# A two-layer quantised LoRA kernel: the first five steps reordered, and one addition per step moved from VectorE to GpSimd

### Which function is being tuned?

```python
lora_delta = lora_B @ lora_A * 0.5                       # 1024 x 1024, rank 64
cb = codebook / max(abs(codebook))
wg = (weight + lora_delta).reshape(O, I // 128, 128)
normalized = wg / scale                                  # scale = exp(scale_log)
thresholds = (cb[:-1] + cb[1:]) * 0.5
quantized = cb[searchsorted(thresholds, normalized)]
w = (quantized - normalized) + normalized                # kept in this order
w_eff = (w * scale).reshape(O, I) + lora_delta
x1 = x + x @ w_eff.T                                     # x: 8 x 256 x 1024
y = x1 + x1 @ W + (x1 @ A[idx]) @ Bm[idx]                # W: 1024 x 1024, rank 16
```

### Which lines change?

Loads, splits and the small products of the first steps are put in another order; the LoRA factor B is split in three pieces instead of two, VectorE takes five of the low splits instead of two, and the raw weights of steps 2 and 3 get a staging row of their own, so that they need not wait for a buffer. `accumulate(0)` runs all its products with the high part first. From the first step on `minus_norm` writes its result to SBUF. From step 5 on GpSimd does `plus_norm`, between `low_weff` and `normalise` in its list, and VectorE goes on with `count` meanwhile; its `dequantise` comes later in the list.

```diff
 # GpSimd
-            for p in range(1, STEPS + 1):
-                if p + 1 < STEPS:
-                    normalise(p + 1)
...
-                if p >= 2 and p - 2 < LAST:
-                    low_weff(p - 2)
...
+            def plus_norm(k):
+                d = quan[:, k % 3, :]
+                pool.wait_ge(passed, 2 * k + 1)
+                g.tensor_tensor(d, d, norm[:, k % NN, :], ALU.add).then_inc(passed, 1)
+            normalise(1)
+            diag(1)
+            add_eye(0)
+            low(W[0])
+            normalise(2)
+            diag(2)
+            diag(3)
+            low_weff(0)
+            low(A0[1])
+            low(A1)
+            low(W[2])
+            normalise(3)
+            diag(4)
+            diag(5)
+            low_weff(1)
+            normalise(4)
+            diag(6)
+            diag(7)
+            low(W[4])
+            low_weff(2)
+            normalise(5)
+            low(W[6])
+            low(W[7])
+            low_weff(3)
+            normalise(6)
+            for p in range(6, STEPS + 1):
+                if p - 2 < LAST:
+                    low_weff(p - 2)
+                plus_norm(p - 1)
                 if p + 1 < STEPS:
                     normalise(p + 1)
 # ScalarE
+            masks(0, range(0, 3))
+            copy_delta(1)
+            masks(0, range(3, NM))
+            copy_delta(2)
+            high(W[0])
+            masks(1, range(0, 2))
+            high(W[1])
+            masks(1, range(2, 4))
+            high_weff(0)
+            masks(1, range(4, NM))
...
+            for m in range(5, STEPS + 2):
...
                 if m < STEPS:
                     masks(m, range(0, 3))
...
                     masks(m, range(3, NM))
...
-                if m >= 2:
-                    high_weff(m - 2)
+                high_weff(m - 2)
 # VectorE
+            for i in range(6, STEPS + 1):
+                count(i, 0)
+                minus_norm(i - 1)
+                for n in range(1, 5):
+                    count(i, n)
+                dequantise(i - 1, 0)
+                count(i, 5)
+                dequantise(i - 1, 1)
+                dequantise(i - 1, 2)
+                count(i, 6)
+                dequantise(i - 1, 3)
```

More of the change, by code:

```diff
@@ L45, in two_layers @@
         ident = sb(ctx, "ident", [P, P], f32)
-        NS = DT + 3
+        NS = DT + 4
         early = ExitStack()
@@ L117, in two_layers @@
         weight_in = [sem(f"weight_in{i}") for i in range(2)]
+        weight_early_in = [sem(f"weight_early_in{i}") for i in range(2)]
         x_in = [sem(f"x_in{i}") for i in range(2)]
@@ L173, in two_layers @@
         block = ctx.enter_context(nc.Block())
-        B0, A0, A1 = [("b0", 0), ("b0", 1)], [("a0", 0), ("a0", 1)], ("a1", 0)
+        B0, A0, A1 = [("b0", 0), ("b0", 1), ("b0", 2)], [("a0", 0), ("a0", 1)], ("a1", 0)
         W = [("w", t) for t in range(DT)]
         SLOT = {"b0": 0, "a0": 1, "a1": 2, "w": 3}
-        SPLITS = [B0[0], A0[0], B0[1], W[0], W[1], A1, A0[1], W[2], W[3], W[4], W[5], W[6], W[7]]
-        BY_POOL = [B0[0], A0[0], W[1], A1, A0[1], W[2], W[3], W[4], W[5], W[6], W[7]]
-        BY_VECTOR = [B0[1], W[0]]
+        SPLITS = [B0[0], A0[0], B0[1], B0[2], W[0], W[1], A0[1], A1, W[2], W[3], W[4], W[5], W[6], W[7]]
+        BY_POOL = [B0[1], B0[2], W[0], A0[1], A1, W[2], W[4], W[6], W[7]]
+        BY_VECTOR = [B0[0], A0[0], W[1], W[3], W[5]]
         LAST = STEPS - 1
@@ L189, in columns @@
         def columns(piece):
-            return (slice(0, QC), slice(QC, D))[piece[1]] if piece[0] in ("a0", "b0") else slice(0, D)
+            if piece[0] == "b0":
+                return (slice(0, QC), slice(QC, 2 * QC), slice(2 * QC, D))[piece[1]]
+            return (slice(0, QC), slice(QC, D))[piece[1]] if piece[0] == "a0" else slice(0, D)
         def staged(piece, rows=slice(0, P)):
@@ L228, in block_of, with raw_weight, weight_wait @@
             return slice(t * QC + g * P, t * QC + (g + 1) * P)
-        BY_V = 2
+        BY_V = 1
+        EARLY_WEIGHT = (2, 3)
+        def raw_weight(k):
+            if k in EARLY_WEIGHT:
+                return stage[:, DT + 3, (k - 2) * SE:(k - 1) * SE].rearrange("p (t c) -> p t c", t=OP)
+            return wraw[:, k % 2, :, :]
+        def weight_wait(eng, k):
+            if k in EARLY_WEIGHT:
+                eng.wait_ge(weight_early_in[k - 2], 16)
+            else:
+                eng.wait_ge(weight_in[k % 2], 16 * (1 if k < 2 else k // 2))
         def wsum_wait(eng, k):
@@ L276, in load_factor @@
                 done = (staged_in, rest_in)[n][SLOT[name]]
-                c = columns((name, n))
+                c = (slice(0, QC), slice(QC, D))[n]
                 sp.dma_start(stage[:, SLOT[name], c], src[:, c]).then_inc(done, 16)
@@ L290, in load_weight @@
                 q, j = k // NJ, k % NJ
[L291 to L294, removed]
+                if k >= 4:
+                    wsum_wait(sp, k - 4 if k < 6 else k - 2)
+                landed = weight_early_in[k - 2] if k in EARLY_WEIGHT else weight_in[k % 2]
+                sp.dma_start(raw_weight(k), weightT[j, :, :, q * QC:(q + 1) * QC]).then_inc(landed, 16)
             sp.dma_start(ex[:, 0, :], scale_log).then_inc(scale_log_in, 16)
@@ L301, in _ @@
             load_factor("b0", lora0_bT, 1)
-            sp.dma_start(ids[:], adapter).then_inc(ids_in, 16)
             load_weight(1)
             load_w(0)
+            sp.dma_start(ids[:], adapter).then_inc(ids_in, 16)
+            load_weight(2)
             load_w(1)
+            load_factor("a0", lora0_a, 1)
+            load_w(2)
+            load_weight(3)
+            load_w(3)
             sp.wait_ge(ids_in, 16)
@@ L308, in _ @@
                 load_a1(b)
-            load_factor("a0", lora0_a, 1)
-            load_weight(2)
-            for t in range(2, DT):
+            for t in range(4, DT):
                 load_w(t)
-                if t == 3:
-                    load_weight(3)
             for k in range(4, STEPS):
@@ L408, in normalise @@
                 pool.wait_ge(delta_sb, k + 1)
-                pool.wait_ge(weight_in[k % 2], 16 * (k // 2 + 1))
+                weight_wait(pool, k)
                 if k >= NN:
@@ L412, in normalise @@
                 n = norm[:, k % NN, :]
-                g.tensor_tensor(n, delta[:, k % ND, :], wraw[:, k % 2, :, :].rearrange("p t c -> p (t c)"),
+                g.tensor_tensor(n.rearrange("p (t c) -> p t c", t=OP),
+                                delta[:, k % ND, :].rearrange("p (t c) -> p t c", t=OP), raw_weight(k),
                                 ALU.add).then_inc(wsum_g, 1)
@@ L432, in low_row @@
                                 ALU.subtract).then_inc(row_lo_g, 1)
-            low(B0[0], slice(R0, P))
-            low_wait(pool, B0[0])
-            low(A0[0])
+            norm_wait(pool, 0)
+            low(B0[1], slice(R0, P))
+            low(B0[2], slice(R0, P))
+            low_wait(pool, B0[2])
             diag(0)
+            pool.wait_ge(scale_ready, 2)
+            normalise(1)
             diag(1)
             add_eye(0)
-            pool.wait_ge(scale_ready, 1)
-            for p in range(1, STEPS + 1):
+            low(W[0])
[24 more added lines that the diff above has]
+                plus_norm(p - 1)
                 if p + 1 < STEPS:
                     normalise(p + 1)
[L444 to L450, removed]
-                if p >= 2 and p - 2 < LAST:
-                    low_weff(p - 2)
[L453 to L458, removed]
                 if p >= 8 and p % NJ == 0:
@@ L528, in _ @@
             high(B0[1])
+            high(B0[2])
             act.wait_ge(brk_ready, 1)
-            EARLY_HIGH = {0: [W[0], W[1]], 1: [A1, A0[1], W[2]], 2: [W[3], W[4]], 3: [W[5], W[6]], 4: [W[7]]}
-            for m in range(STEPS + 2):
+            masks(0, range(0, 3))
[8 more added lines that the diff above has]
+            masks(1, range(4, NM))
+            copy_delta(3)
+            for piece in (A0[1], A1, W[2]):
+                high(piece)
+            masks(2, range(NM))
+            copy_delta(4)
+            high(W[3])
+            high_weff(1)
+            masks(3, range(NM))
+            copy_delta(5)
+            for piece in (W[4], W[5]):
+                high(piece)
+            masks(4, range(0, 2))
+            high_weff(2)
+            masks(4, range(2, NM))
+            copy_delta(6)
+            for piece in (W[6], W[7]):
+                high(piece)
+            for m in range(5, STEPS + 2):
                 ended = m // NJ - 1 if m >= 6 and m % NJ == 2 and m < 16 else None
@@ L535, in _ @@
                 oldest = m // NJ - 2 if m >= 8 and m % NJ == 0 and m < 18 else None
-                if m and m + 2 < STEPS:
+                if m + 2 < STEPS:
                     copy_delta(m + 2)
@@ L539, in _ @@
                     masks(m, range(0, 3))
-                    if m == 0:
-                        copy_delta(1)
                     if ended is not None:
@@ L545, in _ @@
                     masks(m, range(3, NM))
```

(73 more changed lines are left out.)

### What does the profiler show before the change?

The page is one execution under the profiler, slowest core; times in us unless marked ns, Lnnn a source line. Parts: engine busy times, 40 slices in busy tenths (PEclk is TensorE's granted clock), DMA queues, the critical chain, the costliest instruction groups (busy, mean ns, idle before and its releaser), DMA issues.

```text
span 363.6 us, 4436 instructions
## 1 busy us (share of the span) xinstructions
PE 317.3 (87%) x1480; PEld 265.1 (73%) x1480; DVE 176.7 (49%) x307; ACT 149.8 (41%) x242; POOL 97.4 (27%) x97
## 2 busy tenths in 40 slices
PE   1301578799999999999999999999999999999996
PEld 1301456587887887888888888888888888888884
DVE  6991764989999999832244042042040320420100
ACT  3852575778988988334152031041230310310100
POOL 2257568947587593500000000000000000000000
PEclk9999998699999999999999999999999999999999
DMA  6394000011010310410516124143061241300111
GB/s 187 124 321 181 0 29 32 0 59 32 29 58 31 102 44 2 142 31 2 173 63 226 59 79 153 58 132 157 0 216 72 79 152 58 115 32 26 59 58 58
DMA packets 13186, 31.17 MB, mean 86 GB/s; under 512 B 2290, under 2 KB 7666, under 8 KB 12146
## 3 DMA queue, kind: packets, MB, share of 16 engines
q1 hardware_dynamic: 13170, 30.98, 24.8%
HBM read 22.58 MB, written 8.39 MB: 85 GB/s over the span
## 4 chain that ended last, share of the span: by engine, by line
PE 73%; POOL 7%; ACT 7%; issue 4%; DVE 3%; SPq 3%; DMA 2%; ACTq 0%; POOLq 0%; DVEq 0%
PE acc L938 15%; PE acc L939 15%; PE acc L940 15%; PE acc L882 5%; ACT mask L489 5%; PE acc L884 5%; PE acc L883 5%; PE ps_u L930 4%; POOL w_lo L396 3%; DVE q_ps L711 2%; PE acc L946 2%; DMA wraw<-weight 1%; POOL a_lo L396 1%; DMA ids<-adapter 1%; SPq L284 1%
## 5 line engine op out<-in xcount | busy, mean ns | idle before, releaser
L938 PE MATMUL acc<-m_hi,x_hi 128*128 128x512 f32 x240 | 93.5, 389 | 0.0
L939 PE MATMUL acc<-m_lo,x_hi 128*128 128x512 f32 x240 | 93.5, 389 | 0.0
L940 PE MATMUL acc<-m_hi,x_lo 128*128 128x512 f32 x240 | 93.4, 389 | 0.0
L711 DVE SCALAR_TENSOR_TENSOR q_ps<-mask,dcb,q_ps 128x512 f32<-128x512 uint8 x96 | 72.0, 750 | 21.2 <-ACT mask L489 20.7
L882 PE MATMUL acc<-w_hi,weff_hi 128*128 128x512 f32 x128 | 53.2, 416 | 12.8 <-issue 12.8
L489 ACT ACTIVATE mask<-norm,negbrk 128x512 uint8<-128x512 f32 x96 | 60.9, 716 | 2.1 <-DVE norm L695 2.1
L804 DVE COPY y<-acc 128x512 f32<-128x512 f32 x15 | 10.4, 691 | 100.4 <-PE acc L946 100.4
L884 PE MATMUL acc<-w_hi,weff_lo 128*128 128x512 f32 x128 | 52.6, 411 | 0.0
L883 PE MATMUL acc<-w_lo,weff_hi 128*128 128x512 f32 x128 | 52.5, 410 | 0.0
L940 PEld LDWEIGHTS acc<-m_hi,x_lo 128*128 128x128 f32 x240 | 45.1, 188 | 9.4
L938 PEld LDWEIGHTS acc<-m_hi,x_hi 128*128 128x128 f32 x240 | 45.1, 188 | 9.1
(11 more groups left out here) (99 smaller groups left out, 405.2 us busy)
## 6 DMA issues: line engine op xcount, KB each, us to landing
x_raw<-xT SPq DMA_DIRECT2D x8, 1024.0 KB, 4.8
y_out<-y SPq DMA_DIRECT2D x15, 512.0 KB, 2.7
wraw<-weight SPq DMA_DIRECT2D x16, 256.0 KB, 2.8
stage<-w SPq DMA_DIRECT2D x8, 512.0 KB, 7.7
b_raw<-lora_b SPq DMA_DIRECT2D x64, 64.0 KB, 2.2
stage<-lora_a SPq DMA_DIRECT2D x8, 64.0 KB, 1.8
y_out<-y SPq DMA_DIRECT2D x2, 256.0 KB, 2.0
stage<-lora_bT SPq DMA_DIRECT2D x1, 384.0 KB, 4.3
```

Of the source, the lines that this page charges most:

```text
L711: v.scalar_tensor_tensor(out=bank, in0=mask[:, k % 2, n - 1, :], scalar=dcb[:, n:n + 1], in1=bank, op0=ALU.mult, op1=ALU.add).then_inc(sel ...
L938: t_.matmul(bank, x_hi[s][:, i, tok], m_hi[:, i, cols], start=(i == 0), stop=False)
L939: t_.matmul(bank, x_hi[s][:, i, tok], m_lo[:, i, cols], start=False, stop=False)
L940: t_.matmul(bank, x_lo[s][:, i, tok], m_hi[:, i, cols], start=False, stop=False)
```

### What were the times without the change?

| | before |
|---|---|
| median of 3 runs | 364.87 us (363.51 to 365.26) |
| the profiled execution | 365.47 us, span 363.6 us |
| busy: PE, VectorE, ScalarE, GpSimd | 317.3, 176.7, 149.8, 97.4 us |
| VectorE busy in 80 to 90 us and in 120 to 130 us of the span | 10.00 and 10.00 of 10 us |
| GpSimd busy in the same two stretches | 6.62 and 7.24 of 10 us |
| TensorE busy in 0 to 40 us of the span | 7.22 us |
| granted clock, 50 to 60, 60 to 70, 80 to 90 us | 0.83, 0.72, 1.00 |
| last `dequantise` of step 0 / first `high_weff` of step 0 | starts at 25.80 us / at 39.58 us |
| first matmul of `accumulate(0)` | 41.57 us |
| `plus_norm` on VectorE, 16 times | 695 ns each |

### What did the forecast say?

GpSimd's list was to bound the early steps, a closed loop through GpSimd and ScalarE the late ones: 364.9 - 18 + 22 + 2 + 1, about 372 us, range 362 to 380.

### What happened to the run time?

The kernel now needs 3.8% more time.

The changed kernel takes 378.05 us (median of 4, 377.99 to 378.1) against 364.35 us before; the ratio is 1.0375, 95% interval 1.0346 to 1.0404. It is slower by 13.7 us. Its profiled execution has a span of 376.3 us, where that of before had 363.6.

What follows compares the result with a forecast made beforehand.

Steps and rivals of the forecast that it cites:

- the early gain: First five steps: GpSimd's list, about 45 us of work, becomes the limit; step 4 reaches TensorE at about 65 us, 18 earlier.
- the late loss: Steps 4 to 13: nine passes of a closed GpSimd-ScalarE loop lose 22 us, accumulator copies between masks add about 2.
- The round: Late steps: normalise, six masks, high split, low split and plus_norm in a closed loop, 9.2 us a step against 6.8.
- VectorE loses 0.7 us a step: Late steps: VectorE was said to have 0.7 us less work in each step.
- TensorE's clock: New gaps in TensorE's work may cost about 1 us through its clock.

### Why was the prediction right, and which terms were off?

The prediction was 372 us, slower by 7, with 362 to 380 as its range; measured were 378.05 us. The direction and the mechanism held, and the range held with 2 us to spare. One term of the sum, the early gain, was too large by 5.4 us, for a reason that the prediction did not have; the late loss came out 1.8 us above its forecast. Both misses have the same sign, so the sum of +7 us fell 6.7 us short of the measured +13.7.

**Main cause.** From step 5 on GpSimd's list runs low split of step p-2, addition of p-1, normalise of p+1. ScalarE makes the masks of p+1 before the high split of p-1, and the low split of p-1 stands ahead of the next addition and normalise. That is a loop with one round a step, and it paces the late steps at 9.56 us where they went at 6.70, 25.8 us lost between steps 4 and 13. (A step is dated by the start of its first high split on ScalarE.) With only the normalise put back ahead of the low split the kernel went from 378.05 to 365.41 us, and a step to 7.90 us; what was still lost there is VectorE's, as told below. With the addition on VectorE and in PSUM the same move was worth 13.1 us, from 360.62 to 347.52, and a step went from 8.32 to 6.88 us.

**The round, forecast 9.2 us: right.** It was summed from the rows of before as 2.4 for normalise, 3.8 for six masks, 0.35, 1.4 and 1.3 us, and is 9.3 us in the trace of the change. With the addition taken out of it the round is 8.1 us with VectorE's chain in PSUM and 8.3 us with it in SBUF. The steps with accumulator copies between the masks take 10.5 us. From step 4 to step 13 the forecast had 85 us and 86.1 were measured. The late loss was forecast as 22 + 2, and came as 25.8 us; about 1 us of the difference is that the forecast took the steps of before at 6.8 us and their splits come 6.70 apart.

**The early gain, forecast 18 us: 12.6 us.** The split of step 4 came at 68.1 instead of 80.7 us, and TensorE took step 4 at 70.1 us where 65 was forecast. The forecast made GpSimd's list the limit, about 45 us of work, each operation priced by its row of before. The list is the limit: the chain that ended last runs through GpSimd for most of the time from 26 to 63 us. But the change also makes `minus_norm` write SBUF instead of PSUM (the two on-chip memories that the kernel uses), so that VectorE's `plus_norm` and `dequantise` read two SBUF inputs; GpSimd's additions and subtractions do too, and the two engines now stop each other. With `plus_norm` back on VectorE, the chain in PSUM and normalise ahead of the low split, the split of step 4 came at 61.8 us, a gain of 18.9 us. Up to that split GpSimd's work, the same list of operations, took 49.2 us in the change and 45.7 with VectorE's chain in PSUM. So the forecast had the order of the lists right and missed the change of place. This is the term that failed. The prediction does not mention where the intermediate lies, though the description of the change states it.

**The timeline of the changed kernel, VectorE and GpSimd, shows the stop:**

```profile
43.42 0.34 DVE L797 SCALAR_TENSOR_TENSOR quan<-quan,scale,delta 128x128 f32<-128x128 f32 x1
43.53 2.48 POOL L414 TENSOR_TENSOR w_lo<-stage,w_hi 128x1024 fp32r<-128x1024 f32 x1
43.68 0.74 DVE L771 SCALAR_TENSOR_TENSOR q_ps<-mask,dcb,q_ps 128x512 f32<-128x512 uint8 x1
...
44.34 1.82 DVE L797 SCALAR_TENSOR_TENSOR quan<-quan,scale,delta 128x128 f32<-128x128 f32 x1
...
45.97 0.78 POOL L451 TENSOR_TENSOR weff_lo<-quan,weff_hi 128x256 fp32r<-128x256 f32 x1
46.08 0.74 DVE L771 SCALAR_TENSOR_TENSOR q_ps<-mask,dcb,q_ps 128x512 f32<-128x512 uint8 x1
46.73 0.34 DVE L797 SCALAR_TENSOR_TENSOR quan<-quan,scale,delta 128x128 f32<-128x128 f32 x1
```

GpSimd's split of a row of W runs from 43.53 to 46.01 us. The `dequantise` that starts at 44.34 takes 1.82 us instead of 0.34 and ends at 46.16, just behind it. The `count` at 43.68 reads one input from SBUF and one from PSUM, and is not touched. It is not one case: of the 64 `dequantise` of the changed kernel 36 took over 400 ns, and each of the 36 ends 0.15 us after a GpSimd instruction. The place by itself costs nothing: where nothing is in its way `dequantise` takes 0.34 us from either memory. The Trainium skill says the same (SBUF — State Buffer, section "SBUF: two separate sides"): VectorE and GpSimd share a pair of ports as an exclusive lock, taken by a VectorE operation with two SBUF inputs against a GpSimd one that reads SBUF, for the whole instruction. The trace agrees: 793 ns on average with both inputs in SBUF, 342 to 347 ns with one in PSUM.

**"VectorE loses 0.7 us a step": not so.** It gave up an addition that held it for 0.60 us. With the loop open and the addition on GpSimd its step was 7.76 us in the trace, against 6.95 before: four counts in a row, each needing the last, cost 0.59 us more than four with other work between them, and `dequantise` 0.79 us more, mostly in two that wait for a GpSimd instruction to end. With the addition back on VectorE, still in SBUF and the loop open, the kernel took 362.53 us, 2.9 less than with it on GpSimd. The term is not in the sum of the forecast, so it cost the forecast nothing.

**TensorE's clock, forecast about 1 us: not separated.** The granted clock in the late part fell with the gaps: between 70 and 80 us and between 120 and 130 us of the changed kernel it was 0.70 and 0.86, a mean between the levels 1.2 and 2.4 GHz, against 0.94 and 1.00 before. The last accumulation starts 12.6 us later than before (170.01 against 157.39 us) and the span is 12.7 us longer, so the clock left no visible mark of its own on the end. In all seven kernels traced the time from the start of the last accumulation to the end of the span is the same, 206.2 us: every difference in time arises before it.

**The whole account,** as differences from the kernel before, each time by its ratio: the early order alone -16.1 us; VectorE's chain moved to SBUF +15.1; the addition moved to GpSimd, loop open, +3.1; the loop closed +11.5; together +13.7 us. The order in which the parts are taken matters (closing the loop first costs 13.3, then SBUF only 8.8, and the addition on GpSimd 7.6), because in the late steps loop and collisions hide behind each other.

### What carries over to other kernels?

When an operation moves from one engine's list to another's, draw the waits in program order over two steps: if the new place makes next step's first operation stand behind this step's last, the sum of the whole chain becomes the pace, however idle each engine is. Look also at where the operands lie after the move, since an intermediate taken from PSUM to SBUF can make two engines that ran side by side take turns. And time a change part by part: here 16 us of gain lay inside a change that lost 14.

### What did the runs show of the hardware?

- VectorE and GpSimd, both with two float32 inputs in SBUF, take turns. A 128x128 `dequantise` took between 335 and 2493 ns in the changed kernel, and the 128x512 addition on VectorE 676 to 2382 ns. All 36 `dequantise` over 400 ns end 145 to 154 ns after a GpSimd instruction. With the first input in PSUM, no `dequantise` of the kernel before took more than 353 ns.
- The stop goes both ways. In the changed kernel GpSimd's 128x256 subtraction, 722 ns at the least, took up to 1849 ns, beside a 128x1024 low split on VectorE.
- A 128x512 `count` that waits for the `count` right before it starts 0.86 us after it (4 in 3.32 us, the last 0.74). With an independent operation between them each holds the engine for 0.66 us. An independent operation of 0.26 us fitted in at a cost of 0.06 us (0.66 + 0.26 against 0.86).
